# One block for all six phases and its weight tables, memory placed by hand, and the next phase's first tiles ahead of an attention's last output product

## The chip, the cores and the metric

The kernel runs on one core of one Trainium2 chip. The metric is the device time of one execution in microseconds (us). The core has five engines with an instruction stream each: TensorE (PE, matrix products into PSUM), VectorE (DVE), ScalarE (ACT), GpSimd (POOL) and SyncE (SP, which here issues DMAs). They meet through semaphores alone.

## The reference

The input x has 4 sequences of 512 tokens with 256 features. Two layers follow, each a macaron: half a feed-forward, attention, half a feed-forward, every one on a layer norm of x and added to x.

- Layer 0's feed-forward has weights that are looked up: `w = lut[idx]` with 16 values, gate and up from 256 to 688, `h = silu(gate) * up`, down back to 256. It is computed twice with the same weights.
- Layer 0's attention has 16 heads of 16 features, a position bias and a causal mask.
- Layer 1's feed-forward is a mixture of experts, also computed twice: `scores = sigmoid(flat @ centroids.T) + bias`, the top 4 of 16 experts by score, their scores normalised, and for each expert `relu(flat @ w1 + b1) @ w2 + b2` of inner width 176, times its gate. Two shared experts and the input itself are added.
- Layer 1's attention has 16 query heads, 4 key and value heads, rotary positions and a causal mask.

## The kernel before, in words

The phases follow one another: the lookup tables (`ffn_weights`), ffn (phase 0), attention (1), ffn (2), MoE (3), attention (4), MoE (5). Each of the seven opens its own `nc.Block()`, which holds one function for each engine. At the end of a block all engines meet before any goes on to the next block. SBUF comes from a stack: tiles of a phase are freed when its context closes.

Every product is made in split precision: a number is a rounded "hi" part and a "lo" rest, and `three_passes` (lines 210 to 214) multiplies hi by hi, lo by hi and hi by lo. ACT makes the hi parts, POOL or DVE the lo parts. PSUM has 8 banks.

**ffn_phase** (line 581). A loop over 4 batches (one sequence each) and 6 tiles of the inner width. PE computes gate and up of tile m (`up(m)`, 12 products of 512 columns, banks 0 to 3) and, two tiles later, `down(m - 2)` into banks 4 to 7. ACT does silu, DVE multiplies to `h`, ACT makes `HH`, POOL `HL`. The order on ACT at tile m is hi(m - 1), silu(m), then a piece of the next phase's weights. In phase 2 these pieces are `moe_items` (line 609): tile 0 of the MoE's weights at m = 2 of batch 0, the first constant (`consts_hi`, line 564, which waits for all four constants) at m = 3, and so on. SP loads in phase 2 all 25 MoE tiles and then the constants (lines 620 to 622). At a batch's end DVE adds the result to X in four operations (`epilogue_add_dve`, line 281).

**moe_phase** (line 766). 4 batches and 25 tiles of inner width; the first 3 tiles belong to the shared experts, the others need the gates. For batch 0 the way to the gates is: router product after tile 0 (line 1048, 24 small products), sigmoid on ACT, the top 4 and the normalisation on DVE (`best_scores`, `gate_values`, lines 923 to 966), transposition on PE behind tile 3 (line 1051), copy on ACT, a DMA to DRAM, and broadcasting DMAs from there into `GB` on SP's queue (line 824), then the product of `HR` and `GB` on DVE (line 984). For later batches the gates are made a batch ahead. In phase 5 the first 8 tiles are loaded and split during attention; SP loads the other 17 as the block starts (line 829).

**attn_phase** (line 1076). A written plan (`put`, lines 1165 to 1211) gives each event a slot and a rank, and every engine goes through the sorted list `core`. PROJ makes queries and keys of a batch (banks 6 and 7 by turns), ROPE, HI and LO rotate and split them, PLACE moves them by DMA into `QZ` (SP, line 1284) and `KS` (POOL, line 1329). S is the score product for the row maxima (DVE, line 1448), ST the transposed one that ACT exponentiates into `PT`. PV is the product with V (line 1607), 4 heads at a time, 16 in all. NORM and CTX normalise on DVE, then ACT and POOL split into `CTXH` and `CTXL` (line 1339). OUT is the output product (line 1621), two times 12 products of 256 columns for a batch, and XADD adds it to X (line 1493). The plan's end is PV 15, NORM, CTX 7, OUT (3, 0), OUT (3, 1) and their XADD.

## Time and profile before

| what | us |
|---|---|
| median of 3 runs | 1395.75 (1394.91 to 1403.49) |
| the profiled execution's own time | 1395.27 |
| its span, first to last instruction | 1393.5 |
| PE busy | 1298.4 (93%) |
| DVE busy | 817.7 (59%) |
| ACT busy | 626.8 (45%) |
| POOL busy | 497.3 (36%) |

The own time is that of the execution that the profile comes from; its span lacks what lies before the first and after the last instruction. Busy is time in which at least one instruction of the engine runs. Matrix products overlap, so the duration of one is longer than the distance to the next. The granted clock is the share of TensorE's full 2.4 GHz that the chip let through.

The phases begin at these times of the span: tables 0, ffn 57.5, attention 157.7, ffn 399.1, MoE 503.5, attention 822.7, MoE 1072.4.

### The profile page before, as it was taken

The numbers are of one execution on the slowest core, as the hardware profiler recorded it, in microseconds if no ns is written. First come the engines' busy times: TensorE is split into PE (matmuls) and PEld (weight loads), VectorE is DVE, ScalarE is ACT, GpSimd is POOL, SyncE is SP. The second block draws the span as 40 slices with busy tenths as digits, with TensorE's granted clock in tenths as the row PEclk, the third lists the DMA queues.
The fourth block names the chain that finished last, engine by engine and source line by source line (L and its number), as shares of the span: only waits on it lengthen the run. The fifth ranks groups of instructions, "written<-read, shape, count | busy, mean of one in ns | idle before, by whom it ended". The sixth has DMA issues, their size and how long they took to land. (4 is left out here: it accounts for less than half of the span.)

```text
span 1393.5 us, 20739 instructions
## 1 busy us (share of the span) xinstructions
PE 1298.4 (93%) x7312; PEld 1000.4 (72%) x7312; DVE 817.7 (59%) x2243; ACT 626.8 (45%) x1111; POOL 497.3 (36%) x478
## 2 busy tenths in 40 slices
PE   7999889999979999999999988999997999999998
PEld 4688666666557878888787865666665787878786
DVE  8856588888536735443443349878873664333422
ACT  3443245545624444454444423545554654444443
POOL 0243423323013324453434453153300534344344
PEclk9999989999989999999999998999999999999999
DMA  7200354344050003323221213211201522222223
GB/s 187 59 0 1 51 67 70 51 66 70 2 187 8 1 9 121 113 75 82 69 80 61 97 42 89 63 41 30 47 13 64 160 75 75 77 67 79 69 90 107
DMA packets 57303, 94.58 MB, mean 68 GB/s; under 512 B 13328, under 2 KB 18320, under 8 KB 57008
## 3 DMA queue, kind: packets, MB, share of 16 engines
q1 hardware_dynamic: 51792, 84.03, 21.8%
q0 software_dynamic: 5120, 9.12, 4.1%
q8 instruction: 58, 0.95, 0.3%
q14 instruction: 45, 0.37, 0.1%
q10 hardware_dynamic: 288, 0.11, 0.0%
HBM read 70.54 MB, written 2.36 MB: 52 GB/s over the span
## 5 line engine op out<-in xcount | busy, mean ns | idle before, releaser
L984 DVE TENSOR_TENSOR HFM<-HR,GB 128x512 f32<-128x512 f32 x176 | 139.0, 794 | 332.5 <-ACT HR L865 165.3
L907 POOL TENSOR_TENSOR HLM<-HFM,HHM 128x512 fp32r<-128x512 f32 x176 | 234.5, 1334 | 276.9 <-ACT HHM L878 275.9
L221 PE MATMUL PS<-W,HHM 128*128 128x512 f32 (+1 forms) x800 | 299.0, 407 | 11.3 <-POOL HLM L907 11.3
L1376 ACT ACTIVATE PT<-PS 128x512 f32<-128x512 f32 (+1 forms) x352 | 177.5, 557 | 174.9 <-PE PS L1591 138.1
L1448 DVE CUSTOM_DVE_ANT_0 PS<-PS,MKB 128x128 f32<-128x128 f32 (+3 forms) x512 | 234.0, 522 | 19.1 <-PE PS L1557 18.7
L222 PE MATMUL PS<-W,HLM 128*128 128x256 f32 (+1 forms) x800 | 227.8, 285 | 0.0
L865 ACT ACTIVATE HR<-PS,B 128x512 f32<-128x512 f32 (+1 forms) x200 | 137.6, 688 | 157.9 <-PE PS L214 157.9
L221 PEld LDWEIGHTS PS<-W,HHM 128*128 128x128 f32 (+1 forms) x800 | 153.1, 191 | 57.8 <-POOL HLM L907 21.3
L878 ACT ACTIVATE HHM<-HFM 128x512 fp32r<-128x512 f32 x176 | 111.2, 632 | 139.3 <-PE PS L222 96.1
L212 PE MATMUL PS<-XH,W 128*128 128x512 f32 (+1 forms) x400 | 161.3, 403 | 5.5 <-PEq L583 3.2
L214 PE MATMUL PS<-XL,W 128*128 128x512 f32 (+1 forms) x400 | 160.7, 402 | 0.0
L213 PE MATMUL PS<-XH,W 128*128 128x512 f32 (+1 forms) x400 | 160.1, 400 | 0.0
L222 PEld LDWEIGHTS PS<-W,HLM 128*128 128x128 f32 (+1 forms) x800 | 153.8, 192 | 5.6
L1579 PE MATMUL PS<-QZ,KS 128*128 128x512 f32 (+2 forms) x384 | 134.3, 410 | 15.6 <-ACT PT L1376 10.5
L1557 PE MATMUL PS<-KS,QZ 126*128 126x128 f32 (+3 forms) x512 | 127.3, 363 | 13.0 <-DVE NM L1448 9.7
L1579 PEld LDWEIGHTS PS<-QZ,KS 128*128 128x128 f32 x384 | 68.8, 191 | 45.1 <-ACT PT L1376 35.9
L1557 PEld LDWEIGHTS PS<-KS,QZ 126*128 126x128 f32 x512 | 74.5, 200 | 30.6 <-issue 14.9
L212 PEld LDWEIGHTS PS<-XH,W 128*128 128x128 f32 (+1 forms) x400 | 76.9, 192 | 24.0 <-issue 5.1
L751 POOL TENSOR_TENSOR HL<-HF,HH 128x512 fp32r<-128x512 f32 x40 | 53.4, 1336 | 106.8 <-ACT HH L697 106.8
L214 PEld LDWEIGHTS PS<-XL,W 128*128 128x128 f32 (+1 forms) x400 | 76.2, 190 | 18.8
L213 PEld LDWEIGHTS PS<-XH,W 128*128 128x128 f32 (+1 forms) x400 | 76.5, 191 | 11.5 <-issue 0.2
L1607 PE MATMUL PS<-PT,V 128*32 128x512 f32 (+3 forms) x1024 | 75.5, 436 | 5.2 <-ACT PT L1376 5.2
(150 smaller groups left out, 2176.0 us busy)
## 6 DMA issues: line engine op xcount, KB each, us to landing
GB<-gates SPq DMA_DIRECT2D x64, 256.0 KB, 3.2
RAW<-in_m_w SPq DMA_DIRECT2D x50, 256.0 KB, 5.8
QZ<-QKH SPq DMA_DIRECT2D x128, 64.0 KB, 2.3
GB<-gates SPq DMA_DIRECT2D x32, 224.0 KB, 2.9
GB<-gates SPq DMA_DIRECT2D x32, 192.0 KB, 2.8
KS<-QKH POOLq DMA_DIRECT2D x80, 64.0 KB, 3.6
GB<-gates SPq DMA_DIRECT2D x32, 160.0 KB, 2.5
QZ<-QKL SPq DMA_DIRECT2D x64, 64.0 KB, 3.6
```

Of the source, the lines that this page charges most:

```text
L212: pe.matmul(psum, w_hi, x_hi, start=start, stop=False)
L213: pe.matmul(psum, w_lo, x_hi, start=False, stop=False)
L214: return pe.matmul(psum, w_hi, x_lo, start=False, stop=stop)
L221: pe.matmul(PS[:, 4 + j, :].rearrange("p (a n) -> p a n", a=2), h_hi[:, tok], w, start=first, stop=False)
L222: mm = pe.matmul(PS[:, 4 + j, 0:D], h_lo[:, tok], w[:, 0, :], start=False, stop=stop)
L865: act.activation(HR[0:w, k % HRN, :], PS[0:w, 1 + k % BANKS, :], ACT.Relu, bias=B1[0:w, m:m + 1]).then_inc(ms["relu"], 1)
L907: pool.tensor_tensor(HL[0:w, k % 2, :], h_tile(k), HH[0:w, k % 2, :].bitcast(F32), ALU.subtract).then_inc(ms["hl"], 1)
L984: dve.tensor_tensor(HF[:, k % 2, :], HR[:, k % HRN, :], GB[:, n % NG, :], ALU.mult).then_inc(ms["h"], 1)
L1376: act.activation(PT[:, m % RING, 0:w], PS[:, st_bank(m), 0:w], ACT.Exp, scale=0.25).then_inc(A["exp"], 1)
L1448: dve.tensor_tensor_reduce(out=src, in0=src, in1=MKB[:, SEQ - n:], scale=-1.0, scalar=-2.0 * PAD, op0=ALU.add, op1=ALU.min, accum_out=NM[: ...
L1557: mm = pe.matmul(PS[:, b0 + h, c0:c0 + n], QZ[0:MAXROW, z, qt * P:(qt + 1) * P], KS[0:MAXROW, kidx(a, z), 0:n], start=True, stop=True)
L1579: pe.matmul(dst, KS[:, kidx(a, z), kt * P:(kt + 1) * P], QZ[:, z + heads[0]:z + heads[-1] + 1, kt * P:SEQ], start=True, stop=False)
```

## The change

All phases go into one block. Each phase function records its engine functions in a `Phase` object and returns it; at the end one `nc.Block()` runs them in order. Nothing makes the engines meet at a phase's end, so each wait that the meeting stood for is now written out: PE waits for the events that free its banks, the others for the events that free memory. SBUF addresses are set by hand (`place`, from the low or the high end). The ffn's hidden tiles share memory with attention's `PT`; masks of the table phase keep a ring of 12.

An attention's PE program calls `block.next.first_pe(pe)` right behind its last PV. In ffn (phase 2) that is `up(0)` and `up(1)`; in MoE (phase 5) `up(0)`, the router product and `up(1)`. The first PROJ products of an attention get banks 0 to 3 (layer 0) or 1 to 3 (layer 1). The memset of `V` goes from DVE to POOL; in layer 1 the memset of `QZ` goes ahead of the key rows. In phase 2 SP waits for the last XADD before it loads the MoE tiles; in phase 5 for the last PV before it loads the late tiles.

```diff
+        def place(ctx, name, shape, dt, side):
+            size = -(-math.prod(shape[1:]) * (2 if dt == BF16 else 4) // 32) * 32
+            offset = mem["low"] if side == "low" else mem["high"] - size
+            ctx.callback(mem.update, {side: mem[side]})
+            mem[side] = offset + size if side == "low" else offset
...
+        def x_events(phase):
+            return ONE + 2 * BATCHES * sum(PHASES[n] in ("ffn", "moe") for n in range(phase))
...
+                class Tables:
...
+                    def wait_weights(eng):
+                        eng.wait_ge(fs["sums_used"], used_by(FIRST_DOWN - 1))
...
+                    def wait_most(eng):
+                        eng.wait_ge(fs["sums_used"], used_by(N_UNITS - 2))
...
+                    def wait(eng):
+                        eng.wait_ge(fs["sums_used"], used_by(N_UNITS - 1))
+                        eng.wait_ge(fs["tail_used"], evictions(DVE_TAIL, parts_of(DVE_TAIL, "dve")))
...
+            def memory_free(eng):
+                if occ == 0:
+                    tables.wait(eng)
+                else:
+                    eng.wait_ge(a0["pv"], BATCHES * QUADS)
...
                 @block.sync
                 def _(sp):
                     if att:
+                        memory_free(sp)
                         att.load(sp)
                     if moe:
+                        sp.wait_ge(a0["x"], 2 * BATCHES)
                         moe.load_tiles(sp, range(MT))
                         moe.load_consts(sp)
...
+                FIRST = 2 if occ else 0
+
+                @block.first
+                def _(pe):
+                    pe.wait_ge(xl_ready, 4 * phase * DH + DH)
+                    for m in range(FIRST):
+                        up(pe, 0, 4 * occ, m)
...
                         pe.wait_ge(xl_ready, g * DH + DH)
+                        if s == 0:
+                            tables.wait_weights(pe)
                         for m in range(FT):
-                            up(m)
+                            if b or m >= FIRST:
+                                up(pe, u, s, m)
+                            if m == LAG and s == 0:
+                                tables.wait(pe)
+                            if m == LAG and b == 0 and occ:
+                                pe.wait_ge(a0["x"], 2 * BATCHES)
...
                 def _(act):
+                    memory_free(act)
...
                 def _(pool):
+                    memory_free(pool)
+                    if occ:
+                        pool.wait_ge(a0["ctx_lo"], BATCHES * QUADS // 2)
...
-                        if b == 0:
+                        if b == 0 and mw.ready < MT:
+                            sp.wait_ge(a1["pv"], BATCHES * QUADS)
                             mw.load_tiles(sp, range(mw.ready, MT))
                         if b == 1 and att:
+                            sp.wait_ge(x_updated, x_events(phase))
                             att.load(sp)
...
+                @block.first
+                def _(pe):
+                    b, par, s, e, g = STEPS[0]
+                    pe.wait_ge(xl_ready, g * DH + DH)
+                    for k in range(FIRST):
+                        up(pe, b, par, s, k)
+                        if k == 0:
+                            pe.wait_ge(ms["ct_lo"], occ + 1)
+                            router(pe, s, par)
...
+                    if occ == 0:
+                        pe.wait_ge(fs["h"], ONE + 2 * BATCHES * FT)
...
                             if k == LAG:
                                 pe.wait_ge(x_updated, ONE + e * 2)
+                                if b == 0 and occ:
+                                    pe.wait_ge(a1["x"], 2 * BATCHES)
...
+                FIRST_BANKS = {("PROJ", 0, n, 0): n for n in range(4)} if first_layer else {
+                    ("PROJ", 0, 1, 0): 1, ("PROJ", 0, 0, 0): 2, ("PROJ", 0, 0, 1): 3}
...
                 def bank_free(pe, event):
+                    if event in FIRST_BANKS:
+                        if first_layer:
+                            pe.wait_ge(fs["h"], ONE + BATCHES * FT)
+                        else:
+                            pe.wait_ge(ms["relu"], ONE + BATCHES * MT)
+                        return
                     n = turns.index(event) - 2
                     if n < 0:
+                        pe.wait_ge(x_updated, x_events(phase))
                         return
...
                     if not first_layer:
+                        pool.memset(QZ[:, 0:4, :].bitcast(F32), 0.0).then_inc(A["qz_zero"], 1)
+                        pool.wait_ge(y_done, x_events(phase))
                         att.load_key_rows(pool, KS, NK)
-                        pool.memset(QZ[:, 0:4, :].bitcast(F32), 0.0).then_inc(A["qz_zero"], 1)
+                    pool.memset(V[:, :, :, HD:], 1.0).then_inc(A["zero"], 1)
...
-                    dve.memset(V[:, :, :, HD:], 1.0).then_inc(A["zero"], 1)
...
+                        if x == ("PV", NQ - 1):
+                            block.next.first_pe(pe)
...
+        attn0.next, attn1.next = ffn1, moe1
+        phases = (lut, ffn0, attn0, ffn1, moe0, attn1, moe1)
+        with nc.Block() as block:
...
+            @block.tensor
+            def _(pe):
+                for phase in phases:
+                    phase.pe(pe)
```

## Rows read from the trace of the kernel before

**Rows 1.** The page: span, busy time by engine, granted clock in 40 slices.

```profile
span 1393.5 us, 20739 instructions
...
PE 1298.4 (93%) x7312; PEld 1000.4 (72%) x7312; DVE 817.7 (59%) x2243; ACT 626.8 (45%) x1111; POOL 497.3 (36%) x478
...
PEclk9999989999989999999999998999999999999999
```

**Rows 2.** Waits: engine, line, waited for, us in total, times, longest.

```profile
PE PS L212 <- PEq L583: 6.3, 2, 3.2
...
PE PS L212 <- PEq L1090: 5.2, 2, 4.0
...
PE PS L212 <- PEq L771: 2.5, 1, 2.5
...
PE PS L212 <- PEq L356: 2.1, 1, 2.1
```

**Rows 3.** Stretches: us, busy by engine (count), PEclk, DMA share, GB/s.

```profile
390.80:394.20 3.40, 3.40 (x16) 3.40 (x17) 0.60 (x1) 0.00 (x0) 0.00 (x0) 0.50 0.00 0
...
1128.10:1131.50 3.40, 3.40 (x12) 2.82 (x11) 0.80 (x2) 2.84 (x6) 1.58 (x2) 0.50 0.00 0
```

**Rows 4.** The chain that ended last: start us, us, what.

```profile
1125.33 2.58 PE PS L1015 x24
```

**Rows 5.** Timeline, 153 to 171 us: start, us, engine, line, operation [idle before, releaser].

```profile
153.48 1.08 PE L657 MATMUL PS<-WD,HREST 112*128 112x512 f32 x4
...
156.19 0.69 DVE L288 SCALAR_TENSOR_TENSOR X<-PS,X 128x512 f32<-128x512 f32 x1
...
163.05 0.75 DVE L1399 SCALAR_TENSOR_TENSOR QKL<-PS,BQK,QKH 128x512 fp32r<-128x512 f32 x1 [1.39 <-ACT QKH L1351]
...
164.10 1.11 POOL L1329 DMA_DIRECT2D KS<-QKH  x2 [1.91 <-DVE QKL L1399]
...
170.67 1.27 PE L1557 MATMUL PS<-KS,QZ 126*128 126x512 f32 x6 [1.90 <-DMA KS<-QKL]
```

**Rows 6.** Timeline, 384 to 400 us, around the end of the first attention.

```profile
384.01 2.36 PE L1607 MATMUL PS<-PT,V 128*32 128x512 f32 x32 [1.68 <-ACT PT L1376]
...
390.71 0.51 PE L212 MATMUL PS<-AW,CTXH 128*128 128x256 f32 x1 [4.33 <-POOL CTXL L1339]
...
395.37 0.69 DVE L1493 TENSOR_TENSOR X<-PS,X 128x512 f32<-128x512 f32 x1 [1.07 <-PE PS L214]
...
399.11 12.93 SPq L543 DMA_DIRECT2D RAW<-in_m_w  x24
```

**Rows 7.** Timeline, 418 to 424 us: ACT's first constant and PE's down product.

```profile
421.00 0.23 ACT L567 ACTIVATE CT<-CR 128x32 fp32r<-128x32 f32 x1 [7.31 <-DMA RB<-in_L_ffn_bias]
...
423.16 0.49 PE L221 MATMUL PS<-WD,HH 128*128 128x512 f32 x1 [1.76 <-POOL HL L751]
```

**Rows 8.** Timeline, 502 to 516 us, the way to the first gates.

```profile
502.51 0.69 DVE L288 SCALAR_TENSOR_TENSOR X<-PS,X 128x512 f32<-128x512 f32 x1
...
509.74 0.23 DVE L935 TENSOR_TENSOR SC<-SC,RB 128x64 f32<-128x64 f32 x1 [5.68 <-ACT SC L847]
...
513.26 0.23 DVE L965 TENSOR_TENSOR G<-GK,G 128x64 fp32r<-128x64 f32 x1
...
515.02 0.60 PE L1022 MATMUL PS<-IDENT,G 128*128 128x128 f32 x4
```

**Rows 9.** Timeline, 833 to 839 us, the start of the second attention.

```profile
833.88 0.69 DVE L1408 TENSOR_TENSOR RA<-PS,COS 128x512 f32<-128x512 f32 x1 [1.61 <-PE PS L214]
...
838.07 2.26 PE L1557 MATMUL PS<-KS,QZ 126*128 126x512 f32 x6 [0.58 <-DMA QZ<-QKL]
```

**Rows 10.** Timeline, 1060 to 1083 us, around the end of the second attention.

```profile
1060.05 2.36 PE L1607 MATMUL PS<-PT,V 128*32 128x512 f32 x32 [1.67 <-ACT PT L1376]
...
1071.37 0.69 DVE L1493 TENSOR_TENSOR X<-PS,X 128x512 f32<-128x512 f32 x1 [0.96 <-PE PS L214]
...
1082.40 0.60 PE L1022 MATMUL PS<-IDENT,G 128*128 128x128 f32 x4
```

More of the change, by code:

```diff
@@ L347, in parts_of, with evict @@
                     return (0, 1) if eng == "act" else ()
-                def evict(op, n, i, parts):
+                def evict(op, n, i, parts, used):
                     for (rows, cols, dst), part in moves(n, i, parts):
-                        op(dst(part), PS[H * part:H * part + rows, unit_bank(n, i), cols]).then_inc(fs["sums_used"], 1)
+                        op(dst(part), PS[H * part:H * part + rows, unit_bank(n, i), cols]).then_inc(used, 1)
                 def used_by(n):
-                    return sum(evictions(u, (0, 1)) for u in range(n + 1))
@@ new lines, in ffn_weights, with _ @@
+                block = Phase()
+                @block.sync
+                def _(sp):
+                    for n, (c0, widths) in enumerate(units):
+                        w = sum(widths)
+                        for half in range(2):
+                            sp.dma_start(IX[H * half:H * half + H, c0:c0 + w],
+                                         t["f_idx"][:, c0:c0 + w]).then_inc(fs[f"idx{n}"], 16)
+                        if n == 2:
+                            load_x(sp)
+                @block.gpsimd
@@ L445, in kernel_program @@
+            return WG, WD, block, Tables
+        RING = 13
+        PtBytes = collections.namedtuple("PtBytes", ("offset", "end"))
         class AttnWeights:
@@ L588, in ffn_phase @@
                 HREST = sb(ctx, f"HREST{phase}", [P, SEQ], F32R)
+                assert mem["low"] <= PT0.end
                 def h_hi(m):
@@ L791, in moe_phase @@
                 HL = mb("HLM", [P, 2, SEQ], F32R)
[L792 removed]
+                block = Phase()
                 LAG, HI_LAG = 4, 3
@@ L1003, in _, with router @@
                     epilogue_add_dve(dve, e, b)
+                def router(pe, r, par):
+                    for j in range(TT):
+                        tok = slice(j * P, (j + 1) * P)
+                        for f in range(DH):
+                            dst = PS[:, 0, j * NR:(j + 1) * NR]
+                            for n, (x_, c_) in enumerate(((XH, 0), (XL, 0), (XH, 1))):
+                                mm = pe.matmul(dst, x_[:, par, f, tok], CT[:, c_, f, :],
+                                               start=f == 0 and n == 0, stop=f == DH - 1 and n == 2)
+                    mm.then_inc(ms["logits"], 1)
@@ new lines, in up @@
+                def up(pe, b, par, s, k):
+                    m, w = MORDER[k], MW[MORDER[k]]
+                    if b == 0:
+                        pe.wait_ge(ms["w_lo"], occ * MT + max(k + 1, mw.ready))
+                    pe.wait_ge(ms["relu"], ring(s, MT, k, BANKS))
+                    for f in range(DH):
+                        cols = slice(f * P, f * P + w)
+                        mm = three_passes(pe, PS[0:w, 1 + k % BANKS, :], W[:, mw.slot(k), 0, cols], W[:, mw.slot(k), 1, cols],
+                                          XH[:, par, f, :], XL[:, par, f, :], f == 0, f == DH - 1)
+                    mm.then_inc(ms["hid"], 1)
@@ L1007, in _ @@
                     for b, par, s, e, g in STEPS:
-                        def router(r, par):
-                            for j in range(TT):
-                                tok = slice(j * P, (j + 1) * P)
-                                for f in range(DH):
-                                    dst = PS[:, 0, j * NR:(j + 1) * NR]
-                                    for n, (x_, c_) in enumerate(((XH, 0), (XL, 0), (XH, 1))):
-                                        mm = pe.matmul(dst, x_[:, par, f, tok], CT[:, c_, f, :],
-                                                       start=f == 0 and n == 0, stop=f == DH - 1 and n == 2)
-                            mm.then_inc(ms["logits"], 1)
@@ new lines, in kernel_program, with _ @@
+            mw1.late_tiles()
+            moe1 = moe_phase(5, 1, 3 * BATCHES, mw1)
+        attn0.next, attn1.next = ffn1, moe1
+        phases = (lut, ffn0, attn0, ffn1, moe0, attn1, moe1)
+        with nc.Block() as block:
+            @block.sync
+            def _(sp):
+                for phase in phases:
+                    phase.sp(sp)
+            @block.scalar
+            def _(act):
+                for phase in phases:
+                    phase.act(act)
+            @block.gpsimd
+            def _(pool):
+                for phase in phases:
+                    phase.pool(pool)
+            @block.vector
+            def _(dve):
+                for phase in phases:
+                    phase.dve(dve)
+            @block.tensor
+            def _(pe):
+                for phase in phases:
+                    phase.pe(pe)
```

320 lines of the change are left out of this document (166 added, 154 removed).

## The prediction

> **What bounds the kernel now.** I read the page first: the span is 1393.5 us and TensorE (PE) is busy for 93% of it, so only what moves PE, or a chain that PE stands behind, counts [rows 1]. Then the waits: PE waits 11.0 us in total on its own queue's first instruction at block edges, split over six edges [rows 2]. These are what one block can take away directly. Last the timeline around each edge, because an edge costs more than its gap: engines restart empty behind it, and PE's granted clock has fallen after a long wait. In 390.8 to 394.2 us, after a wait of 4.33 us, it was 0.50, which is the 1.2 GHz level, and so it was at 1128.1 to 1131.5 us, right behind a router product [rows 3, 4]. A run of half clock 3.4 us long costs 1.7 us of work done at the 2.4 GHz level. At full clock four products of 512 columns take 1.08 us, the last of them some 0.39 by itself, so one starts every 0.23 us [rows 5]; 256 columns take half of that by estimate, 0.118. At the third edge the output product, 24 of 256 columns, took 4.6 us instead of 2.8 [rows 6].
>
> **The parts, edge by edge.** The profiled execution's own time is 1395.27 us, 0.5 below the median of 1395.75; sums are made against 1395.27.
>
> Edge 1, tables to ffn (57.7 us). Only PE goes ahead: gate tile 0 uses banks 0 and 1 and weights that are long evicted. It starts 2.1 us earlier, where its wait began [rows 2]. ACT and DVE still wait for all evictions, but the first product that needs their silu 0 and h 0 is the third tile's, 5.6 us (24 x 0.233) after the first, and they start no later than now. So the whole 2.1 us is kept (low end 1.5).
>
> Edge 2, ffn to attention (157.7 us). PE's first projections get banks 0 to 3 and follow at 154.6, where the last down product ends. What ends the wait of the first scores is not PE but key placement: they start at 170.67, on the DMA of the key rows, whose issue on POOL began at 164.10, behind the second QKL on DVE at 163.05 [rows 5]. That one waited for the second projection. Now it waits only for DVE itself: X updated at 156.9, statistics and variance 2.4 us, first QKL 0.75, so the second starts at 159.95. Gain 3.1; I take 3.0 (low end 1.7, the shift of the query placement, which hangs on the first QKL). The memset of V (0.9 us) leaves DVE for a POOL that is idle then: nothing.
>
> Edge 3, attention to ffn (386.4 to 423 us), the largest and the one that does not pay. PV ends at 386.37, PE waits 4.33 us for CTXL, does the output product by 395.33, SP starts the next block at 399.11 and PE with it [rows 6]. New: 24 up products (5.6 us) fill the wait, the output product follows at 392.0 at full clock (24 x 0.118 = 2.8), X is updated at 395.5, silu 0 is ready, h 0 at 396.2, the first down product at 398.3. Before, it came behind 36 ups from 399.3 on, the first 12 of them at half clock (5.2 + 5.6 us), at 410.1, so 11.8 us seem to be won. But SP loads 25 MoE tiles and then the constants from the moment X is updated, and ACT takes the first constant at tile 3 of batch 0, ahead of the hi part of tile 3. Before, SP began at 399.11 and ACT was released at 421.00 after 7.31 us idle; PE's down product of tile 3 waited 1.76 us and came at 423.16 [rows 6, 7]. The load needs 21.8 us from SP's first issue. New: SP begins at 395.6, release at 417.5. PE arrives at that product 11.8 earlier, at 409.6, and stands 10 us. So 3.5 us of the 11.8 remain. And after such a wait the clock is low: 0.9 to 2.6 us lost, I take 1.7, nearest to the one 3.4 us run of rows 3. Net 1.8, between 0.8 and 3.5.
>
> Edge 4, ffn to MoE (503.7 us). PE continues at about 500.6 instead of 503.7. What ends last here is the gates: X is updated at 503.2, the gate steps on DVE last 3.75 us (509.74 to 513.49), then the transposition at 515.02, then the DMA of gate rows [rows 8]. Router now at 502.0 to 504.6 (24 products, 2.58 us), scores at 505.0 after the table load, gates at 508.9, PE has just done tiles 1 to 3 (508.8). Transposition 6.1 us earlier, or 4.5 if the clock falls after this router as at 1128. I take 5.4. All later steps of the first batch hang on it alike.
>
> Edge 5, MoE to attention (822.7 us). PE is 2.5 us earlier, but DVE bounds: its chain (statistics, rotations, splits) begins when X is updated, only the gap and a memset before it go: 0.6 us. Further on, the third rotation waited 1.61 us for PE, whose projections now have free banks; the first scores, at 838.07 on the query placement, move 0.6, and DVE reaches them earlier by up to 1.3 [rows 9]. I take 1.2 (0.6 to 1.5). On POOL, the memset of QZ goes ahead of the wait for the last MoE product and V's comes behind the key rows; POOL's next work is the variance, 5 us later: nothing.
>
> Edge 6, attention to MoE (1062.4 us). PV ends at 1062.41. Two ups (2.8) and the router (2.6) go ahead: 1067.8. CTXL is there at about 1066.7, as long after PV as at edge 3, so the output product is 1.1 us late, ends at 1070.7, X is updated at 1071.5 (before 1072.06), and the scores are already there. DVE: 0.5 of memsets and 3.75 of gate steps, 1075.9. PE has done tiles 2 and 3 at 1073.5 and stands 2.4 us. Transposition at 1076.0 against 1082.40 [rows 10]: 6.4, or 4.7 with a low clock over the output product; I take 5.5. SP's 17 late tiles wait for PV alone and go 9.7 us earlier, ahead of the gate rows as before; first needed at tile 8: nothing.
>
> Added waits are on work that has ended, except SP's at edges 3 and 6 and ACT's order at edge 3, all counted. Hand placement alone changes no instruction.
>
> Sum: 2.1 + 3.0 + 1.8 + 5.4 + 1.2 + 5.5 = 19.0 us. 1395.3 - 19.0 = 1376.3; I say **1376.5 us**. Ends of the terms: 1.5 + 1.7 + 0.8 + 4.5 + 0.6 + 4.7 = 13.8 and 2.1 + 3.1 + 3.5 + 6.1 + 1.5 + 6.4 = 22.7, so 1372.6 to 1381.5. The places of the routers against the clock's falls also shift; at best all eight fall less, 8 x 1.7 = 13.6, but I count on none.
>
> One gap is odd: from X updated at 396.06 to SP's 399.11 are 3.05 us, against 0.3 to 0.9 at the other edges. I count it as the edge's. The Trainium skill (Runtime: NRT & Kernel Launch, Instruction fetch mechanics) has each sequencer fetch code in pages ahead of use, and a taken branch to a page that is not there waits for a DMA. By it the gap may be a fetch, which goes with the branch, or comes back at a page's end, though the section calls such crossings mostly hidden.
>
> **Rivals.**
> (a) The constants do not hold ACT: the load is faster when begun alone, or the order leaves slack. Then edge 3 gives 11.8: 1395.3 - 29.0 = 1366. Against it: 25 tiles and constants took 21.8 us, and nothing else was moving. 0.12.
> (b) PE's clock is low from PV on, since PE had waited 1.68 us just before PV. Then the work put ahead takes 11.2 at edge 3 and the product 5.1: X at 403.4, constants 4.4 us later than now; at edge 6 the transposition comes at 1080.9, 1.5 won. Sum 2.1 + 3.0 - 4.4 + 5.4 + 1.2 + 1.5 = 8.8: 1386.5. For: the product waits behind work that it did not need. Against: PV's 32 products hold 4 x (512 + 384 + 256 + 128) = 5120 columns and take 2.36 us, 2.2 columns per ns, which needs the full clock if they run one after the other [rows 6]. 0.13.
> (c) The 3.05 us stay, since they belong to SP's stream and not to the edge: edge 3 falls to -1.2, 1379.3. The fetch rule of the same section of the Trainium skill could do this. 0.07.
> (d) Slower. After the new 10 us stand in the first batch of ffn, the low clock stays. Each us at 1.2 GHz costs 0.5, and 17.2 us are won elsewhere, so it decides from 34 us on; for all 76.5 us of that stage it costs 38: 1395.3 - 19 + 37 = 1413. Against: in the row of the granted clock no slice of 35 us is under 0.8 [rows 1]. 0.03.
> (e) The change does nothing because the edges' gaps are refilled by the same barriers inside: 1395. 0.02.
>
> **How the numbers follow.** The forecast has 0.63. The range runs from 1366 (a) to 1387 (b), which leaves out (d), (e) and a little of the rest; forecast alone: 1372.5 to 1381.5. A change of 1% (14 us, about what this kernel's measurement can tell) is passed by nearly all of the forecast, by (a) and by (c): faster 0.79. Within 1%: (b), (e) and the tail of the forecast, 0.17. Slower 0.04.
>
> **What would show it.** No gap from the queue at six edges. PE's up products between PV and the output product, twice, and the latter in 2.8 us rather than 4.6. In ffn after attention, ACT idle 15 to 16 us before CT and PE idle about 10 us before a down product, with half clock behind. The first gate transpositions of the two MoE phases 12 and 19 us earlier in the span, at 503 and 1063. If PE's wait there is 2 us or less, (a) holds; if the output product still shows 0.41, (b). If the second QKL is not at least 2 us nearer to the phase's start, step 2 is wrong.

## The result

The changed kernel takes 1379.84 us (median of 4 runs, 1379.32 to 1380.86). The kernel before takes 1399.48 (median of 4 runs, 1394.91 to 1403.49; three of them are those of the table of the time before). The ratio of the two is 0.9864, with a 95% interval of 0.9845 to 0.9883, so the change is faster by 1.2 to 1.6%. The profiled execution of after has an own time of 1379.32 us, against 1395.27 for that of before: 15.95 us less. The forecast was 1376.5.

The page of the kernel after, the same lines as in [rows 1]:

```profile
span 1377.5 us, 20687 instructions
...
PE 1290.7 (94%) x7312; PEld 995.8 (72%) x7312; DVE 821.0 (60%) x2241; ACT 627.0 (46%) x1111; POOL 498.4 (36%) x480
...
PEclk9999899999999999999999988999999999999999
```

PE's count of products is unchanged at 7312 and its busy time fell by 7.7 us. Most of that is less low clock: PE was busy for 70.6 us of the stretches at 0.50 in before and for 58.0 in after, and as work takes twice as long there, the difference is worth 6.3 us. The remaining 8.3 of the 16.0 us of span are waits. No wait on PE's own queue is left, where [rows 2] had six, 16.1 us in all.

Now the edges, in the order of the prediction. First the timeline around the end of the first attention (start, us, engine, line, operation, idle before it and what ended that), to be held against [rows 6, 7]:

```profile
378.53 2.36 PE L1741 MATMUL PS<-PT,V 128*32 128x512 f32 x32 [1.67 <-ACT PT L1507]
...
380.82 0.50 PE L227 MATMUL PS<-XH,WGU 128*128 128x512 f32 x1
...
383.92 1.29 POOL L1470 TENSOR_TENSOR CTXL<-TP,CTXH 128x512 fp32r<-128x512 f32 x1 [13.42 <-ACT CTXH L1514]
...
386.51 0.28 PE L227 MATMUL PS<-AW,CTXH 128*128 128x256 f32 x1
...
390.27 13.15 SPq L606 DMA_DIRECT2D RAW<-in_m_w  x25
...
411.44 0.23 ACT L630 ACTIVATE CT<-CR 128x32 fp32r<-128x32 f32 x1 [12.39 <-DMA RB<-in_L_ffn_bias]
...
413.59 0.80 PE L236 MATMUL PS<-WD,HH 128*128 128x512 f32 x1 [9.20 <-POOL HL L849]
```

PE goes from PV straight into the up products and into the output product, without idling. But 21 us after SP's first issue ACT is still waiting for the constants (12.39 us), and 2 us later PE has waited 9.20 us at the down product of tile 3. Edge 3 wins time and hands it back there.

The stretches of after (us, then busy us of PE, PEld, DVE, ACT, POOL with their counts, granted clock, DMA share, GB/s):

```profile
386.50:389.50 3.00, 3.00 (x26) 2.99 (x25) 0.69 (x1) 0.00 (x0) 0.00 (x0) 1.00 0.00 0
408.70:418.90 10.20, 5.31 (x19) 4.82 (x20) 4.07 (x8) 5.21 (x10) 2.56 (x2) 0.50 0.14 41
...
900.20:903.60 3.40, 3.40 (x14) 2.08 (x13) 1.93 (x10) 2.08 (x5) 0.00 (x0) 0.50 0.00 0
1053.80:1057.20 3.40, 3.40 (x12) 2.82 (x12) 0.00 (x0) 1.58 (x3) 0.16 (x1) 0.50 1.00 328
```

The output product of edge 3 now runs at full clock; behind the long wait the clock is 0.50 for 10.2 us. At edge 6 it falls right behind the router's 24 products and covers the second up (6 products, here of 0.63 us instead of 0.40) and the first 0.9 of the output product's 3.3 us.

Edges 4 and 6 in the timeline, to be held against [rows 8, 10]:

```profile
495.32 0.69 DVE L303 SCALAR_TENSOR_TENSOR X<-PS,X 128x512 f32<-128x512 f32 x1
...
498.18 0.23 DVE L1035 TENSOR_TENSOR SC<-SC,RB 128x64 f32<-128x64 f32 x1 [1.71 <-ACT SC L947]
...
501.69 0.22 DVE L1065 TENSOR_TENSOR G<-GK,G 128x64 fp32r<-128x64 f32 x1
...
503.37 0.60 PE L1147 MATMUL PS<-IDENT,G 128*128 128x128 f32 x4
...
1047.32 2.36 PE L1741 MATMUL PS<-PT,V 128*32 128x512 f32 x32 [1.67 <-ACT PT L1507]
...
1059.80 0.69 DVE L1623 TENSOR_TENSOR X<-PS,X 128x512 f32<-128x512 f32 x1 [0.75 <-PE PS L229]
...
1061.05 0.23 DVE L1035 TENSOR_TENSOR SC<-SC,RB 128x64 f32<-128x64 f32 x1
...
1065.49 0.22 DVE L1065 TENSOR_TENSOR G<-GK,G 128x64 fp32r<-128x64 f32 x1
...
1065.77 0.66 PE L1147 MATMUL PS<-IDENT,G 128*128 128x128 f32 x4 [3.22 <-DVE G L1065]
```

Setting the same instruction of both traces side by side gives what each edge was worth. The shift is the start in before less the start in after:

```
                                         before    after   shift   this edge   forecast
first up product of ffn                   57.69    55.38    2.30      2.3         2.1
first score product of attention 1       170.67   166.38    4.29      1.7 (*)     3.0
first PV product of attention 1          199.27   193.80    5.47      2.8 (*)
first down product, ffn 2 (tile 0)       410.10   393.03   17.07     11.6        11.8
same, tile 3                             423.16   413.59    9.57
last down product of ffn 2               500.09   492.90    7.19      1.7         1.8
first gated tile of MoE 1 (HFM)          523.99   510.79   13.20      6.0         5.4
first score product of attention 2       838.07   824.16   13.90      0.8         1.2
last PV product of attention 2          1060.05  1047.32   12.74
router of batch 1, MoE 2                1125.17  1106.65   18.52      5.8         5.5
router of batch 3, MoE 2                1282.16  1262.09   20.07
last bias product of MoE 2              1386.69  1366.65   20.04     in all 20.0  19.0
(*) against 2.6 at the end of the first ffn; the edge counts once, at PV
```

(The edge column leaves out what granted clock alone changed away from edges: a stretch of 0.50 at 900.2 costs 1.1 us inside attention 2, and one behind a router of MoE 2 that before has and after has not gives 1.5. The edges alone make 2.3 + 2.8 + 1.7 + 6.0 + 0.8 + 5.8 = 19.4.)

At edge 2 the first score product and the first PV product tell different amounts. The start of the first attention in after, to be held against [rows 5]:

```profile
156.50 2.06 DVE L1529 SCALAR_TENSOR_TENSOR QKL<-PS,BQK,QKH 128x512 fp32r<-128x512 f32 x3
...
158.20 0.59 POOL L1460 DMA_DIRECT2D KS<-QKH  x1 [0.42 <-DVE QKL L1529]
...
166.38 2.26 PE L1691 MATMUL PS<-KS,QZ 126*128 126x512 f32 x6 [6.00 <-DMA KS<-QKL]
```

POOL issues the first key rows 5.9 us earlier than in before, but the first score product comes only 4.3 earlier, as it now stands 8.2 us behind that issue and stood 6.6 behind it.

At both MoE stages the gated tile moved further than the transposition of the gates ahead of it (4.5 us from there at edge 4, 3.9 at edge 6). Between the two lies the store of the gates to DRAM and the load of their rows back, on SP. The timeline of SP at edge 6, before and then after:

```profile
1072.33 8.28 SPq L543 DMA_DIRECT2D RAW<-in_m_w  x17
...
1083.93 0.33 SPq L819 DMA_DIRECT2D gates<-GF  x1
...
1087.51 2.67 SPq L824 DMA_DIRECT2D GB<-gates  x6
```

```profile
1049.74 8.54 SPq L606 DMA_DIRECT2D RAW<-in_m_w  x17
...
1067.08 0.33 SPq L917 DMA_DIRECT2D gates<-GF  x1
...
1068.68 5.51 SPq L922 DMA_DIRECT2D GB<-gates  x8
```

From the store's issue to the issue of the load that waits for it are 3.58 us before and 1.60 after. In the stretch 1084 to 1086 us the DMA share of before was 0.88, still the 17 tiles; in after the tiles had been moved 22.6 us up (12.7 of which PE itself had won by then) and the DMAs were at 0.00 in 1064 to 1066, ahead of the store. At edge 4 the same step took 3.56 us in before and 1.60 in after, but there the DMAs were idle in before (share 0.07). In the other three kernels below that have all their block ends it takes 1.60 at edge 4 (and 3.34 in one with a single block), so those 2.0 us belong to this one profiled run of before and not to the change: edge 4 is worth about 4.0, and the edges 17.4. At edge 6 those three show 4.21, 5.55 and 6.39, and all that have one block there 1.6 to 1.75. There the step is the longer, the busier the DMAs are from the store to the load: the shares are 0.55, 0.56, 0.72 and 0.80 at 3.58, 4.21, 5.55 and 6.39 us. No run has the one block and the tiles late, so that the tiles make the difference is read from these traces and not tested by itself.

So the work ends 20.1 us earlier (by the last update of X), but the span is only 16.0 us shorter. Four microseconds are lost behind the last piece of work. The ends of the two timelines, before and then after:

```profile
core 0 of [0], span 1393.5 us
...
1390.21 0.69 DVE L288 SCALAR_TENSOR_TENSOR X<-PS,X 128x512 f32<-128x512 f32 x1
```

```profile
core 0 of [0], span 1377.5 us
...
1370.15 0.69 DVE L303 SCALAR_TENSOR_TENSOR X<-PS,X 128x512 f32<-128x512 f32 x1
```

From the end of the last update of X to the end of the span are 2.6 us in before and 6.7 in after, and nothing counted as busy lies there. The instructions that the views of busy time leave out show it: each block ends with a DRAIN on every engine, and GpSimd's is long. All of them, from the traces of the two kernels, with the transfers that GpSimd had issued since the one before:

```
           start     lasts   transfers                    start     lasts   transfers
before     23.98     1.77       0            after      1365.66    11.63     132
          148.65     1.99       7
          389.35     9.23      96
          494.55     1.42       0
          817.16     1.65       3
         1065.39     3.50      26
         1385.69     1.41       0
```

In before, the drain of 9.23 us ends at 398.58; that is what the 3.05 us between X and SP's first issue at edge 3 were [rows 6]. In after, there is one drain for all, begun at 1365.66 when GpSimd has done its last tile, and it ends at 1377.29, 4.1 us after SP, which waits for the last store, has reached its own DRAIN (1373.19).

### The profile page after: what moved, and what is told of

It reads as the page before. It is cut to its first block and busy times, and to the rows that moved or that the text cites. A ratio compares the mean times of both kernels' runs of the same rounds, so it can differ in the third digit from the quotient of the medians.

```text
span 1377.5 us, 20687 instructions
## 1 busy us (share of the span) xinstructions
PE 1290.7 (94%) x7312; PEld 995.8 (72%) x7312; DVE 821.0 (60%) x2241; ACT 627.0 (46%) x1111; POOL 498.4 (36%) x480
## 5 line engine op out<-in xcount | busy, mean ns | idle before, releaser
L1713 PE MATMUL PS<-QZ,KS 128*128 128x512 f32 (+2 forms) x384 | 134.6, 411 | 13.6 <-ACT PT L1507 11.2
```

The source lines that it names most:

```text
L1713: pe.matmul(dst, KS[:, kidx(a, z), kt * P:(kt + 1) * P], QZ[:, z + heads[0]:z + heads[-1] + 1, kt * P:SEQ], start=True, stop=False)
```

## The experiments

The theories to be told apart: at edge 3 the load of the constants binds; at the end GpSimd's drain binds; the block ends, and not the placement or the work put ahead, are what the 19 us were. The four runs of the first group share one set of runs of before (median 1398.73), the second four another (1398.86) and the last four a third (1399.88). The single runs of before spread from 1393.3 to 1405.5, so for effects of a few microseconds the shift of an instruction between two traces is used beside the medians.

**The constants ahead of the weight tiles**

```diff
-                        moe.load_tiles(sp, range(MT))
                         moe.load_consts(sp)
+                        moe.load_tiles(sp, range(MT))
```

> The kernel after, with the MoE constants' loads put on the SP queue ahead of the 25 weight tiles, and nothing else. Theory (the head work of edge 3 won 11.6 us up to the first down product and lost 10 of it to the constants' load): ScalarE's wait of 12.4 us at CT and the wait of 9.2 us at the down product of tile 3 both fall below 1 us, the stretch of clock 0.50 behind it (10.2 us long) goes or shrinks, and the run takes about 1369.5, between 1368 and 1372. Rival (the wait is on something else than the constants, such as the weights' own loads): both waits stay and the run takes 1379. Rival (the weight tiles now land late): CT no longer waits, but TensorE waits for tiles of W at the first batch of the MoE stage, and the run takes 1375 or more.

Measured: 1365.63 us (1362.77 to 1367.51), ratio 0.9768 [0.9736, 0.9799]; its profiled run 1367.51, 11.8 below that of after. The timeline of this kernel at edge 3:

```profile
390.91 0.35 SPq L601 DMA_DIRECT2D CR<-in_m_centroids  x1
...
393.15 13.46 SPq L606 DMA_DIRECT2D RAW<-in_m_w  x25
...
397.29 0.63 ACT L611 ACTIVATE W<-RAW 128x512 fp32r<-128x512 f32 x1 [1.09 <-DMA RAW<-in_m_w]
...
399.57 0.22 ACT L630 ACTIVATE CT<-CR 128x32 fp32r<-128x32 f32 x1
```

CT comes at 399.57 without a wait, 11.9 us earlier than in after, and PE no longer waits for it. The price is 1.09 us on ACT for the first weight tile. The last down product of the stage starts at 481.68 against 492.90: 11.2 us. The stretch of clock 0.50 behind PE's wait, 10.2 us long in after, is gone. The constants bound edge 3. The median is 2.4 us below my range of 1368 to 1372 and the profiled run 0.5; after was timed on another occasion, and a few us of low clock more or less, as the single runs show, are between any two of them.

**GpSimd drained early**

```diff
                 @block.gpsimd
                 def _(pool):
+                    if not occ:
+                        pool.drain()
                     for b, par, s, e, g in STEPS:
```

> The kernel after, with one drain of GpSimd at the start of the first MoE stage, where GpSimd stands idle for about 15 us. Theory (GpSimd's drain at the block's end costs about 1.4 us and 0.08 us for each transfer that GpSimd has issued since its last drain): the last drain falls from 11.63 us to 3.5 to 4, the end of the run comes 4.1 us earlier against the last update of X, and the run takes 1375.8, between 1375 and 1376.6. Rival (the drain at the end waits for the stores of the output or has a fixed cost in a long block): it stays near 11 us and the run takes 1379.9.

Measured: 1371.77 us (1370.15 to 1377.92), ratio 0.9809 [0.9774, 0.9844]. The added drain starts at 489.94, lasts 9.85 us (103 transfers) and holds up nothing; the last one lasts 3.78 us (29 transfers). The end of this kernel's timeline:

```profile
core 0 of [0], span 1376.1 us
...
1372.85 0.69 DVE L303 SCALAR_TENSOR_TENSOR X<-PS,X 128x512 f32<-128x512 f32 x1
```

From the last update to the end are 2.6 us, as in before: 4.1 us won. (This profiled run is the slowest of its five, and its last bias product comes 2.7 us later than that of after. At edge 3 its low clock lasts 13.7 us instead of 10.2, and 1.3 of the 2.7 are lost there; the distance within one trace is free of that.) The median is below after's by 8.1 us and below my range of 1375 to 1376.6. The trace explains 4.1 of that; after was not run beside it, and I have no cause for the rest.

**Both**

> The kernel after, with both edits of the two runs above. If they are independent the run takes 1366, between 1364.5 and 1368; if one gives the other's time back, 1369 or more.

Measured: 1363.78 us (1359.62 to 1365.18), ratio 0.9751 [0.9719, 0.9784]. The median is 0.7 below the 1364.5 to 1368 that I allowed. By the traces the two add up: against after the last update comes 11.4 us earlier and the end another 4.1.

**Both, and the gates ahead of the last two updates of X**

```diff
                         if x[0] == "XADD":
                             a, jj = x[1:]
+                            if (a, jj) == (BATCHES - 1, 0):
+                                block.next.first_dve(dve)
                             dve.wait_ge(A["o"], 2 * a + jj + 1)
...
+                if occ:
+                    block.first_dve = lambda dve: vector(dve, True, False)
```

(first_dve issues the memsets, the best scores and the gate values of batch 0, which are then left out of the second MoE stage.)

> The run with both edits, and at edge 6 the gate steps of the second MoE stage's batch 0 put on VectorE ahead of the last two updates of X instead of behind them. Theory (at edge 6 TensorE waits 3.2 us for G from VectorE, and this is what binds the first down product): that wait falls below 1 us and the run takes 3 us less than the one before it, about 1363. Rival (the two updates then hold the output product's PSUM and the layer norm, and the wait only changes its name): the same time within 1 us, 1366.

Measured: 1359.10 us (1357.05 to 1359.59), ratio 0.9720 [0.9690, 0.9749], the fastest kernel of the study. The timeline of VectorE at edge 6:

```profile
1042.39 0.22 DVE L1041 TENSOR_TENSOR SC<-SC,RB 128x64 f32<-128x64 f32 x1 [2.44 <-ACT SC L950]
...
1045.90 0.23 DVE L1071 TENSOR_TENSOR G<-GK,G 128x64 fp32r<-128x64 f32 x1
1046.05 0.68 DVE L1636 TENSOR_TENSOR X<-PS,X 128x512 f32<-128x512 f32 x1
1047.32 0.69 DVE L1636 TENSOR_TENSOR X<-PS,X 128x512 f32<-128x512 f32 x1 [0.59 <-PE PS L229]
```

G is ready before the first of the two updates, and PE transposes the gates at 1049.89 with no wait, where it had waited 3.22 us in the run before it (1053.27). So that wait was VectorE's order of work. Of the 3.4 us between the two, 1.5 are older: the last PV product came that much earlier. Against PV the last update is 1.5 us later, with the clock at 0.50 ahead of and in the output product, which it was not in the run before; still the router of batch 1 comes 2.7 us nearer to PV. The median is 4.7 us below that run's, where I expected 3; the rest has no cause here.

**No work ahead of the output product**

```diff
-                FIRST = 2 if occ else 0
+                FIRST = 0
```

(in the ffn and in the MoE stage; the tiles and the router are then computed in their own stage)

> The kernel after, without the tiles computed ahead of the last output product (they are computed behind it, in the next phase); the one block stays. Theory (at edge 3 the constants' load sets the next down product whatever TensorE does before it; at edge 6 the tiles ahead fill the 4.8 us in which TensorE otherwise waits for the normalised context, and 3.2 us of that is given back in the wait for G): edge 3 moves by 0 to 1.3 us, to either side; edge 6 loses 1.6 to 3.5 us; the run takes about 1382, between 1379.5 and 1384. Rival (the tiles ahead are what won the time at edge 3 and edge 6, as the forecast's term of 5.5 for edge 6 has it): at least 6 us lost, 1386 or more.

Measured: 1382.31 us (1380.19 to 1385.27), ratio 0.9879 [0.9855, 0.9903], 2.5 above after. PE in this kernel's timeline, around edge 3:

```profile
386.63 0.36 PE L227 MATMUL PS<-AW,CTXH 128*128 128x256 f32 x1 [4.38 <-issue]
...
416.39 0.80 PE L236 MATMUL PS<-WD,HH 128*128 128x512 f32 x1 [5.64 <-POOL HL L849]
```

PE again idles 4.4 us ahead of the output product, and the first down product comes 6.4 us later than in after, of which 1.4 are older. But at tile 3 it waits 5.64 us instead of 9.20, and the stage ends 1.3 us later, at the top of what I allowed. From the last PV product of the second attention to the router of batch 1 it loses 2.2 us. So in the kernel as changed the work put ahead is worth 3.5 us (2.5 by the medians), and the rest is won without it.

**The same with the constants first**

> The kernel with the constants loaded first, without the tiles computed ahead. Theory: with the constants out of the way TensorE's own order of work binds edge 3, so the 4.8 us of waiting for the context now count there: edge 3 loses 4 to 5 us and edge 6 loses 1.6 to 3.5 us against the kernel with the constants first, which gives about 1373, between 1370.5 and 1375. Rival (something else binds edge 3 behind the constants): edge 3 loses under 1 us and the run takes 1368 to 1369.

Measured: 1376.44 us (1373.17 to 1378.91), ratio 0.9828 [0.9802, 0.9854], 10.8 above the kernel with the constants first and 1.4 above the range that I gave. Against that kernel, from PV to the last down product, 4.7 us are lost at edge 3: the theory's 4 to 5, where the run above lost 1.3. The same four microseconds of idling cost more than three times as much once nothing behind them binds. At edge 6, 5.6 us are lost, above my 1.6 to 3.5; the clock there is 0.50 for 6.8 us twice, so how much of it is the missing work and how much the clock is not separated.

**The constants first, in the kernel before**

> The kernel before, with the MoE constants' loads ahead of the 25 weight tiles. Theory: the kernel before waits 7.31 us at CT on ScalarE but only 1.76 us of it reaches TensorE, so this edit alone gives 1.8 us (against 12 in the kernel after): the end of the first FFN-1 batch comes 1.8 us earlier, 1393.5 against 1395.3 for the like run of before. Rival (the edit is worth as much in any kernel): 8 us or more.

Measured: 1394.86 us (10 runs, 1387.43 to 1401.75), ratio 0.9979 [0.9953, 1.0004]. From the last PV product to the last down product it wins 2.2 us (a shift of -1.5 there to +0.7), near the 1.8 of the theory and far from 8. The same edit that gives 11 us after the change gives 2 before it.

**GpSimd drained early, in the kernel before**

```diff
+                            if q == 2 * BATCHES - 2:
+                                pool.drain()
```

(behind the low part of the last context but one)

> The kernel before, with one drain of GpSimd behind each attention's context 6, so that the drain at the block's end finds few transfers left. Theory (the gap of 3.05 us at edge 3 is the other engines waiting for GpSimd's drain of 9.23 us, which grows with the transfers issued): the drain at that edge falls below 2 us, the gap below 0.6 us, and the kernel wins 2.5 us there: 1392.8 against 1395.3. Rival (the gap is something else, code being fetched for one): the drain shrinks and the gap stays.

Measured: 1397.22 us (10 runs, 1395.12 to 1401.85), ratio 0.9984 [0.9969, 1.0000]. The added drain starts at 378.18 and lasts 9.24 us, the one at the block's end 1.38. The timeline of this kernel at edge 3:

```profile
399.74 0.69 DVE L1495 TENSOR_TENSOR X<-PS,X 128x512 f32<-128x512 f32 x1 [1.87 <-PE PS L214]
...
400.71 2.26 SPq L543 DMA_DIRECT2D RAW<-in_m_w  x5
```

From the end of the update (400.43) to SP's first issue are 0.28 us, where [rows 6] had 3.05. The gap was the drain. Of the 2.8 us won there 0.8 are left at the end of the ffn: the output product ran at the low clock for longer, so that X was updated 0.9 us later after PV, and then the constants bind again. The whole run shows nothing that can be told from no change.

**All blocks back, placement and work ahead kept**

```diff
-        with nc.Block() as block:
+        def one_block(phases):
+          with nc.Block() as block:
...
+        for part in [(p,) for p in phases]:
+            one_block(part)
```

> The kernel after, with its phases in a block each again; the hand-placed memory and the tiles computed ahead stay. Theory (the block ends are what cost 18 to 20 us, not the placement): the edges stand as in the kernel before but for edge 6, where the tiles ahead keep 1.6 to 3.5 us; GpSimd's drain of 9 us is back at edge 3 and the last one falls to 1.4 us; the run takes 1392.5, between 1391 and 1396. Rival (the placement or the order of the work won the time): 1385 or less.

Measured: 1399.36 us (10 runs, 1391.93 to 1402.59), ratio 0.9990 [0.9971, 1.0008]: the kernel before again. Its profiled run is the fastest of the ten, 1391.93. Its waits (engine, what, released by: us in total, times, longest):

```profile
PE PS L227 <- PEq L1788: 12.0, 5, 3.3
...
ACT L780 <- PEq L1788: 9.6, 1, 9.6
...
ACT HR L965 <- PEq L1788: 6.7, 1, 6.7
```

The waits on the queue are back, five of them with 12.0 us (before had six with 16.1), and GpSimd's drains are those of before, to 0.02 us each. I expected 0.998 of before (2.8 us less), which the interval holds; it holds no change too. Neither the placement nor the work put ahead wins anything that can be measured with the block ends in place; the interval allows them 4 us at most.

**One block end back, at edge 5**

```diff
+        for part in (phases[:5], phases[5:]):
+            one_block(part)
```

> The kernel after with the early drain of GpSimd, cut into two blocks at edge 5 alone (between the first MoE stage and the second attention). Forecast before the result: edge 5 is worth 1.2 us. The trace of after has it at 0, as TensorE there waits 4.9 us for the rotated tile RA from VectorE: then the shift of the first score product against the run with the early drain alone is within 0.5 us, and the run takes the same 1371.8 (the sums of low clock aside, 2 us). Rival (the block end there costs as much as at edge 2 or 4): 3 to 6 us slower.

Measured: 1374.36 us (1373.41 to 1375.80), ratio 0.9810 [0.9778, 0.9843], 2.6 above the run with the early drain, whose ratio is the same. PE at this edge, in this kernel and then in the one with the early drain alone:

```profile
809.37 0.77 PE L227 MATMUL PS<-XH,AW 128*128 128x512 f32 x1 [2.67 <-PEq L1790]
...
820.87 0.30 PE L227 MATMUL PS<-AW,XH 128*128 128x64 f32 x1 [2.88 <-DVE RA L1540]
```

```profile
821.48 0.42 PE L227 MATMUL PS<-AW,XH 128*128 128x64 f32 x1 [4.93 <-DVE RA L1540]
```

With the block end PE starts 2.67 us late and then waits 2.05 us less for RA. That looks like a wash and I expected one (0.5 us). It is not: from the last bias product of the MoE stage to the first score product the cut kernel loses 2.2 us, as VectorE's own chain starts later too; by the fifth PV product 1.2 of it are left. My expectation of 0.5 was wrong, and the forecast's 1.2 for this edge is within what the cut shows.

**48 more transfers, and 48 memsets**

```diff
+                            if not occ and b >= 2 and k < 24:
+                                n = 24 * (b - 2) + k
+                                pool.dma_start(SPARE[:, 2 * n:2 * n + 2], t["c_ident"][:, 0:2]).then_inc(spare, 16)
```

> The kernel after with 48 more small transfers issued by GpSimd in batches 2 and 3 of the first MoE stage, 8 bytes into each of 128 partitions of an unused tile. Theory (the drain costs 0.08 us for each transfer issued, whenever it landed and however small it was): the last drain grows from 11.63 to 15.5 us, between 15.0 and 16.0, and the end of the run moves as far from the last update of X, from 6.7 to 10.5 us. Rival (it goes by bytes, or by transfers that are still under way): 11.6 us and 6.7 us, as before.

> The same with 48 memsets on GpSimd of the same tile in place of the 48 transfers. Theory: the drain stays at 11.6 us and the end 6.7 us behind the last update of X. Rival (the drain grows with GpSimd's instructions of any kind): 15.5 us and 10.5 us, as with the transfers.

Measured, one run each: 1369.87 us with the transfers, 1375.50 with the memsets. The last drains, from the traces:

```
                  transfers   last drain   last update of X to the end of the span
after                132        11.63            6.7
48 memsets           132        11.63            6.7
48 transfers         180         7.46            2.6
early drain, all      29         3.78            2.6
```

The memsets change nothing, as expected. The transfers do change the drain, but to 7.46 us and not to 15.5: the wrong way. So the cost is tied to GpSimd's transfers, not to its other instructions, and it is not 0.08 us for each transfer without end. Up to 103 transfers the line fits (below); at 132 it is half a microsecond under the line, and at 180 more than eight under. Neither bytes nor transfers still under way explain it: the last one was issued at 961.4, 400 us before. A count that starts over at some number does not fit either: 7.46 us is what 74 transfers would cost, so it would start over at about 106, and 132 would cost what 26 do, 3.5 us. The 48 have another size and another source than the others, which was not separated, so the cause stays open.

## Why the prediction held, and where it did not

- **What bounds the kernel.** Right. With the block ends put back the ratio is 0.9990; the gaps at the edges were the time. One reading is wrong: the waits of [rows 2] add up to 16.1 us and not to 11.0. No term of the sum uses that total.
- **Edge 1** 2.3 us (2.1), by the way described.
- **Edge 2** 2.8 us (3.0) at the first PV product, but by the way described only in part. The second QKL came at 157.16, 5.9 us earlier and 3.3 nearer to the end of the ffn, as said. The first score product, whose move the step forecast, came 1.7 us nearer and not 3.0: its key rows took 1.6 us longer from their issue, which I had taken as fixed, and why is open. The other 1.2 us were won between it and PV. In ten traces of kernels that are the same up to there, that distance is 26.1 to 28.8 us (28.6 in before), so the hit is partly luck.
- **Edge 3** 1.7 us (1.8), the step with most in it. Its path is right: 11.6 won up to the first down product (11.8), SP's first issue 3.4 nearer (3.5), then ACT idle 12.4 us ahead of CT (I had 15 to 16) and PE 9.2 at tile 3 (10), half clock behind. The constants run shows the cause, and the same edit in the kernel before shows that the change made it so dear. ACT idled less than forecast because it reached CT 9.2 us earlier after PV and not 11.8; that costs nothing, as the load ends the wait. Two small errors cancel: the load took 21.2 us from SP's first issue instead of 21.8, and the low clock behind the wait took 2.4 us instead of 1.7, as it lasted 10.2 us and not 3.4.
- **The odd gap of 3.05 us.** I counted it to the edge, and it went with it, as did its cause in the early-drain run of before (0.28 us left). Rival (c) is out. The Trainium skill (Runtime: NRT & Kernel Launch, Instruction fetch mechanics), which I had weighed as a reading of this gap, is not needed for it: a drain on GpSimd accounts for all but 0.3 us. In after SP issues 0.03 us behind the update.
- **Edge 4** 6.0 us in the pair of traces (5.4), but 2.0 of it are the slow store of gates in the one trace of before. Transposition 4.5 us earlier, the low end of my step, and under its condition: the clock fell at 497.4, behind the router. I sized this term too high by about 1.4 us: 4.0 is under its low end of 4.5.
- **Edge 5** 0.8 us (1.2), in the bounds; the cut run gives 1.2 to 2.2.
- **Edge 6** 5.8 us (5.5), by a sum of two errors. The transposition moved 3.9 us beyond what was won already, under the low end of 4.7: low clock fell on the second up and the start of the output product, near to what was foreseen for that end, and the gate steps started later, so PE waited 3.2 us for G where I had 2.4. The transposition came at 1065.77 and not at 1063. Against that, I costed the 17 late tiles at nothing. Moved 22.6 us up, they no longer stand before the gates' store, which gave 2.0 us in this pair and 2.6 to 4.8 against the three other traces with block ends.
- **The block's end: the step that is missing.** No term of the sum has the end of the single block. The sum went edge by edge and took every drain of the old blocks as gone; GpSimd's had only been put off, and at the end there was nothing to hide it: 4.1 us lost. Without it the last piece of work stands at 20.1 us against the forecast's 19.0; with it the time came out 3.3 us above 1376.5. It could have been seen: the 3.05 us gap was its trace, and I left it as odd.
- **The number.** 1379.84 lies in the forecast's own range of 1372.6 to 1381.5, with some luck. Between the two profiled executions 15.95 us were won, and 2.0 of them are the slow store in the trace of before; without it they would be 14.0, just above the 13.8 to which the low ends add up. By the medians it is 19.6 us, as the runs of before are mostly slower than the 1395.27 that the sum starts from.
- **Rivals.** (a) is out in this kernel, but its time is nearly that of the constants run: 1365.63 against 1366. The time of (c), 1379.3, is nearer to the measured one than the forecast's own, by coincidence: it takes 3.05 us off edge 3, and 4.1 us were lost at the end. (b) is out: the output product took 0.28 us a piece at edge 3. (d) is out: the low clock lasted 10.2 us, then full clock came back. (e) is out.

The Trainium skill (VectorE: DVE Perf Modes, The DRAIN you can't avoid) tells apart two sorts of DRAIN and puts the one around the kernel's body at about 12 ns, on all five engines. GpSimd's DRAINs at the ends of blocks fit neither here: they last 1.4 to 11.6 us.

## What to carry to other kernels

When a barrier is removed, ask what it was paying for: work put off at each edge (here GpSimd's drain after its transfers) is paid once at the end, where nothing hides it, unless an early drain is put where the engine idles. When a gap closes, the next thing late on the same path takes what was won, so the order of loads that cost 2 us behind the gap costs 11 without it; look for it before and after. A transfer that nobody waits for can still delay one that somebody does: cost a moved load by what queues behind it, not only by when its data is needed (read from the traces of edge 6, not tested by itself). An edit's worth is that of its edge as it stands: filling 4.4 us of idling on TensorE was worth 1.3 us with the constants in the way and 4.7 without.

## What the runs showed of the hardware

GpSimd's DRAIN takes 1.4 us with no transfer issued since the last one (1.77 at the end of the tables' block) and grows with the transfers issued, though in after the last of them had been issued 400 us before: 1.65 us at 3, 1.99 at 7, 3.50 at 26, 3.78 at 29, 9.23 at 96, 9.85 at 103, which is 0.08 us for each. Beyond that it does not go on: 11.63 at 132 and 7.46 at 180. What sets it there is open. Memsets in between do not count.

The granted clock fell to 0.50 at the end of the 24 router products of 16 columns at edge 6 as at 1128.1 in before [rows 3, 4]; and it was 1.00 for the output product of edge 3, where PE came straight from 24 products of 512 columns. In both places PE had stood 1.67 us ahead of PV and not since. A router's products do not always bring the fall: behind the eight of before it came eight times and behind those of after six times, and at edge 6 it did not come behind the router in the runs with the constants first and with both edits, where the work is the same.

In the first batch of a MoE stage, the small store of the gates to DRAM took 1.60 us in most traces until the load behind it was issued, with the DMA engines at a share of 0.09, and 3.6 to 6.4 us behind the loads of 17 weight tiles. Twice it took 3.34 and 3.56 us with the engines at 0.07; the cause of that is open.
